# Attention's final projection in plain fp32 instead of rounded parts and rests

**Trace summary.** How to read it: one execution, slowest core, us unless ns; L and a number is a source line. 1 busy time by engine, 2 the same in 40 slices (tenths; PEclk the granted TensorE clock), 3 DMA queues, 4 the chain that set the end, 5 groups by cost and what they waited for, 6 DMA issues and landing times.

```text
span 1668.2 us, 26277 instructions
## 1 busy us (share of the span) xinstructions
PE 1397.1 (84%) x8792; PEld 834.6 (50%) x8793; DVE 1192.5 (71%) x1655; ACT 849.4 (51%) x1199; POOL 555.0 (33%) x600
## 2 busy tenths in 40 slices
PE   5631999999984899984549999999999999999996
PEld 2211888888874888884213333333333333333333
DVE  5766777777754455552638888888888888888871
ACT  2211333333323455552137776776776776777764
POOL 2100222222223666662013333333333333333360
PEclk9975999999995999997579999999999999999998
DMA  5612555555466555557755555656555656555510
GB/s 173 193 38 72 177 177 176 177 187 182 174 218 194 156 164 160 163 153 130 108 83 123 120 119 120 132 113 130 121 122 114 135 113 129 122 123 115 114 52 26
DMA packets 137076, 225.18 MB, mean 135 GB/s; under 512 B 17496, under 2 KB 98520, under 8 KB 130328
## 3 DMA queue, kind: packets, MB, share of 16 engines
q1 hardware_dynamic: 123928, 188.29, 44.1%
q0 software_dynamic: 13056, 35.67, 8.6%
HBM read 132.01 MB, written 90.18 MB: 133 GB/s over the span
## 4 chain that ended last, share of the span: by engine, by line
PE 41%; ACT 5%; DMA 2%; SPq 2%; DVE 1%; issue 1%; another core or an unknown queue 0%; DVEq 0%; ACTq 0%
PE at_ps_pv L1566 15%; PE at_ring L1554 11%; PE at_ring L1541 9%; ACT at_pt L1417 5%; PE at_ps_w L469 3%; PE at_ps_w L1584 2%; DMA at_stack<-at_top_part 1%; DVE at_top L1464 1%; PE at_ps_w L1594 1%; DMA at_stack<-at_o_unit 1%; PE at_ps_w L1577 1%; SPq L1302 0%; SPq L1322 0%; SPq L1324 0%; SPq L1285 0%
## 5 line engine op out<-in xcount | busy, mean ns | idle before, releaser
L1464 DVE TENSOR_REDUCE at_top<-at_ring 128x2 f32<-128x1024 f32 x512 | 623.1, 1221 | 136.4 <-PE at_ring L1541 127.1
L1417 ACT ACTIVATE at_pt<-at_ring 128x1024 f32<-128x1024 f32 x512 | 509.4, 1026 | 252.5 <-PE at_ring L1554 228.3
L1554 PE MATMUL at_ring<-at_stack 58*128 58x512 f32 x1024 | 251.0, 496 | 37.8 <-DMA at_stack<-at_top_part 21.0
L1566 PE MATMUL at_ps_pv<-at_pt,at_vx 128*32 128x512 f32 x2048 | 275.8, 611 | 5.3 <-ACT at_pt L1417 2.0
L1541 PE MATMUL at_ring<-at_stack 56*128 56x512 f32 x1024 | 232.8, 452 | 53.6 <-DMA at_stack<-at_o_unit 26.5
L1554 PEld LDWEIGHTS at_ring<-at_stack 58*128 58x128 f32 x1024 | 95.8, 185 | 270.4 <-issue 136.1
L1375 POOL COPY at_vx<-at_v_raw 128x256 f32<-128x256 f32 x64 | 25.2, 396 | 508.6 <-PE at_ps_pv L1566 485.6
L1541 PEld LDWEIGHTS at_ring<-at_stack 56*128 56x128 f32 x1024 | 99.7, 190 | 153.5 <-ACT at_pt L1417 96.1
L1023 POOL DMA_INDIRECT ex_xg<-scratch_xn,ex_stage x144 | 141.0, 979 | 81.2 <-POOL ex_stage L1017 49.5
L1384 POOL DMA_INDIRECT at_yg<-scratch_y,at_stage x128 | 122.7, 959 | 39.8 <-issue 31.1
L469 PE MATMUL sh_ps_gu<-sh_xh,sh_w_part 128*128 128x512 f32 x256 | 85.1, 404 | 38.2 <-DVE sh_xl L664 38.2
(11 more groups left out here) (187 smaller groups left out, 2315.5 us busy)
## 6 DMA issues: line engine op xcount, KB each, us to landing
scratch_qk<-sh_qk_part SPq DMA_DIRECT2D x128, 256.0 KB, 2.4
at_stack<-scratch_qk SPq DMA_DIRECT2D x128, 256.0 KB
scratch_y<-ex_y SPq DMA_DIRECT2D x72, 256.0 KB
at_stack<-scratch_qk SPq DMA_DIRECT2D x128, 128.0 KB
x_in<-in_x SPq DMA_DIRECT2D x16, 512.0 KB, 4.7
scratch_xn<-xn SPq DMA_DIRECT2D x16, 512.0 KB, 3.2
sh_part<-in_x SPq DMA_DIRECT2D x16, 512.0 KB, 4.3
scratch_v<-sh_v_out SPq DMA_DIRECT2D x16, 512.0 KB, 3.4
```

The costliest lines, as they stand in the source:

```text
L1417: nc.scalar.activation(pt[t][:, pi], ring[place["st", k] % RING][:], ACT.Exp, scale=float(HD) ** -0.5).then_inc(exp_ready, 1)
L1464: v.tensor_reduce(top[u % 2][:].rearrange("p (r c) -> p r c", r=2)[:, :, 4 * pi + t], ring[place["s", k] % RING][:], AX, ALU.max).then_inc ...
L1554: last = nc.tensor.matmul(ring[place["st", k] % RING][:, r, :], stack[1][b % 2][rows, 2 * q + pi, t * P:(t + 1) * P], stack[0][b % 2][rows ...
L1566: last = nc.tensor.matmul(ps_pv[32 * i:32 * i + 32, :], vx[:, t, 4 * (u % Q) + i, :], pt[t][:, i % 2, i // 2, :], start=(t == 0), stop=(t ...
```

**Timings so far.**

- median of 3 runs: 1663.29 us (1662.52 to 1668.54)
- profiled execution: 1669.88 us, span 1668.2 us
- busy over the span: TensorE 1397.1 (84%), VectorE 1192.5 (71%), ScalarE 849.4 (51%), GpSimd 555.0 (33%)
- busy in 1200 to 1400 us: TensorE 190.25, VectorE 175.32, ScalarE 141.47, GpSimd 70.95; granted clock 1.00
- busy in 1600 to 1669 us: TensorE 52.33, VectorE 27.96, ScalarE 35.28; granted clock 0.86
- turn and projection, median of one: L1594 273 ns x128, L469 280 ns x384, L1436 580 ns x32, L1488 692 ns x32, L1494 692 ns x32

**Computes.**

```python
xn = _layernorm(x)
q, k, v = heads of (xn @ qkv_w.T)          # 16 heads of 16 values
...
probs = softmax(where(block_mask, q @ k.T * SCALE, -inf))
out = (probs @ v).transpose(0, 2, 1, 3).reshape(B, N, D)
attn = out @ proj_w.T + proj_b             # the final projection, 256 x 256
...
return x + attn + moe_ffn(xn)
```

**Patch.** The outputs, once turned, are copied to SBUF as fp32 by ScalarE; VectorE's subtraction is gone. The final projection is 4 plain fp32 products a part in place of 12 fp32r products. The projection's weights are loaded as they are, and their split (one ScalarE copy, one VectorE subtraction in the shared stage) is gone.

```diff
-            sp.dma_start(proj_in[:], dram["proj_wT"].rearrange("(k p) d -> p k d", p=P)).then_inc(qkv_here, 16)
+            sp.dma_start(keep["proj"][:], dram["proj_wT"].rearrange("(k p) d -> p k d", p=P)).then_inc(qkv_here, 16)
...
-            nc.scalar.copy(keep["proj_part"][0][:], proj_in[:]).then_inc(qkv_high, 1)
...
-            dve.wait_ge(qkv_high, 2)
-            nc.vector.tensor_tensor(keep["proj_part"][1][:], proj_in[:], f32(keep["proj_part"][0][:]), ALU.subtract)
...
-        on_part = [sb(f"on_part{x}", [P, KD, N], F32R) for x in range(2)]
+        onT = sb("onT", [P, KD, N])
...
-            def high_on(b, c):
+            def take_turned(b, c):
                 act.wait_ge(on_in_psum, KD * b + c + 1)
                 if b >= 1:
                     act.wait_ge(fin_in_psum, 2 * b)
-                nc.scalar.copy(on_part[0][:, c, :], ps_w[:]).then_inc(on_high, 1)
+                nc.scalar.copy(onT[:, c, :], ps_w[:]).then_inc(onT_ready, 1)
...
-            def low_on(b, c):
-                dve.wait_ge(on_high, KD * b + c + 1)
-                v.tensor_tensor(on_part[1][:, c, :], ps_w[:], f32(on_part[0][:, c, :]), ALU.subtract).then_inc(on_low, 1)
-
...
-                    if name == "turn" and t in (1, 3):
-                        low_on(which, part_of)
-                    elif name == "final" and t in (1, 3):
+                    if name == "final" and t in (1, 3):
                         add_final(which, part_of)
...
-                taken[0] = on_low, KD * b + c + 1
+                taken[0] = onT_ready, KD * b + c + 1
 
             def final(b, o):
                 if o == 0:
-                    pe.wait_ge(on_low, KD * (b + 1))
+                    pe.wait_ge(onT_ready, KD * (b + 1))
                 work_free()
                 for t in (2 * o, 2 * o + 1):
-                    last = exact_products(
-                        nc, ps_w[:, (t % 2) * D:(t % 2 + 1) * D],
-                        [[on_part[x][:, c, t * P:(t + 1) * P] for x in range(2)] for c in range(KD)],
-                        [[keep["proj_part"][x][:, c, :] for x in range(2)] for c in range(KD)])
+                    for c in range(KD):
+                        last = nc.tensor.matmul(ps_w[:, (t % 2) * D:(t % 2 + 1) * D], onT[:, c, t * P:(t + 1) * P],
+                                                keep["proj"][:, c, :], start=(c == 0), stop=(c == KD - 1))
                 last.then_inc(fin_in_psum, 1)
                 taken[0] = fin_ready, 2 * b + o + 1
```

More of the change, by code:

```diff
@@ L492, in phase_shared @@
         wd_in = sb("wd_in", [P, KF, D])
-        proj_in = sb("proj_in", [P, KD, D])
         w_part = [sb(f"w_part{x}", [P, KD, 2, FS], F32R) for x in range(2)]
@@ L1258, in phase_attention @@
         ot_in_psum, rec_ready, on_ready = sem("ot_in_psum"), sem("rec_ready"), sem("on_ready")
-        on_in_psum, on_high, on_low = sem("on_in_psum"), sem("on_high"), sem("on_low")
+        on_in_psum, onT_ready = sem("on_in_psum"), sem("onT_ready")
         fin_in_psum, fin_ready = sem("fin_in_psum"), sem("fin_ready")
@@ L1449, in _ @@
                     if name == "turn" and t in (1, 3):
-                        high_on(which, part_of)
+                        take_turned(which, part_of)
             take_pv(U - 1)
             for c in range(KD):
-                high_on(B - 1, c)
+                take_turned(B - 1, c)
         @block.vector
@@ L1515, in _ @@
             take_o(U - 1)
-            for c in range(KD):
-                low_on(B - 1, c)
             for o in range(2):
@@ L1685, in build @@
         keep["qkv_part"] = [sb(f"qkv_part{x}", [P, sh.KD, 3 * sh.D], F32R) for x in range(2)]
-        keep["proj_part"] = [sb(f"proj_part{x}", [P, sh.KD, sh.D], F32R) for x in range(2)]
+        keep["proj"] = sb("proj", [P, sh.KD, sh.D])
         keep["qk_w"] = sb("qk_w", [P, sh.KD, 3 * sh.D])
```

**Effect.** The kernel needs nearly the same time, 0.46% more.

| | before | after |
|---|---|---|
| median of 14 runs each | 1667.44 us (1662.52 to 1670.23) | 1673.56 us (1670.52 to 1679.73) |
| ratio to before | | 1.0046, 95% interval 1.0031 to 1.0060: +7.7 us |
| profiled execution | 1669.88 us, span 1668.2 us | 1674.98 us, span 1673.2 us |
| busy in 1200 to 1400 us | PE 190.25, DVE 175.32, ACT 141.47 | PE 190.83, DVE 168.16, ACT 139.74 |

The kernel got slower by about half a per cent. The ratio is not that of the two medians, which lie 6.1 us apart; its interval, 5.2 to 10.0 us, holds both figures. The three runs known at the prediction had a median of 1663.29 us; over 14 runs the kernel before has 1667.44 us.

The account below looks back on a forecast made before the run. Attention between 900 and 1600 us was taken as bound by TensorE. Projection +5.5 us, subtractions nothing, tail cancelling, weights' split perhaps 0.5 us back: sum +5 us, 1668.3 us, range 1660 to 1675; within 0.5% 0.73.

Parts of the forecast that it names:

- the size of the two groups of products: Final projection part: twelve fp32r products take 1.61 us, eight fp32 passes about 1.80 us; 0.18 more, thirty times, 5.5 us.
- fp32 costs two passes at half rate: Projection products: each fp32 product takes two passes, as the pv products do; a pass of 256 columns costs about 0.215 us.
- A weight load that is not hidden, the rival on the slow side: In each fp32 pass a weight load isn't hidden, adding 10 us more; slower by over 0.5% was given 0.17.
- VectorE's freed time gives nothing in the steady part: Steady part: VectorE's subtraction, 0.69 us twice a batch, fits in slack, so taking it off should give nothing.
- The rival, that this time would come back on the path: Subtractions hold up the score banks' ring; 1.4 us a batch returns: about -14 us, 1649 us; faster by over 0.5%: 0.10.
- Every nanosecond of the projection counts in full: Attention, 900 to 1600 us: what a final projection costs TensorE goes into the time in full, about 32 times.
- The tail cancels: Tail: two subtractions go (-1.4 us), but at half clock the products grow from 2.90 to 3.7 us, +0.8 twice.
- The split of the weights gives back 0.5 us: Start and end of the shared stage: dropping the split of the projection's weights may give back 0.5 us.

**Why the prediction was right in direction and place, and short in size.**

**The main cause.** TensorE's time in the final projection. Attention runs in units, four to a batch, and one of them holds the projection of a batch in two parts. In the steady part a projection part was twelve fp32r products of 256 columns, 117 ns from start to start, before the change, and is eight fp32 passes of 216 ns after it; in the chain of waits 1.61 us became 1.92 us. TensorE alone stands on the chain through that unit, so twice 0.32 us lengthened it from 13.46 to 14.07 us in each batch. With the products alone changed and VectorE's subtractions kept, the kernel was 11.7 us slower than before and that unit took 14.08 us; with fifteen fp32r products in place of twelve, a group of almost the same length, it was 11.7 us slower too and the unit took 14.14 us. So it is the length of the group and not its kind.

**The whole.** Forecast was 1668.3 us (1660 to 1675), 5.0 us above the median then known, with a change within 0.5% held likeliest. Measured was 1673.56 us, 1.0046 times the kernel before (1.0031 to 1.0060), by that ratio 7.7 us more. The range held the time and the direction of the sum was right, but the slowdown was put too low. The forecast time is 5.3 us too low; 4.2 us of that is the start, a median of three runs (1663.29 us) where 14 runs give 1667.44 us.

**The step that failed: the size of the two groups of products.** The prediction read the twelve products as 12 at about 127 ns and 0.09 us of fill. They are 12 at 117 ns and 0.20 us for entering and leaving the group. Both splits give the 1.61 us of the chain, but only the 0.20 us carries over to a group with fewer, longer passes. The average of 127 ns is what one gets by spreading the late start of the second product (0.22 us behind the first) over all of them: 1.40 us from the first start to the twelfth, over eleven steps. The eight passes were sized right at 0.215 us (measured 0.216) and then given only 0.09 us of edge, so the group was put at 1.80 us (1.81 by its own terms, 1.72 and 0.09) where it takes 1.92, and the difference at 0.18 where it is 0.32 us. Thirty times 0.32 is 9.6 us in place of 5.5; seen in the unit lengths it was 15 x 0.61, 9.1 us, inside the interval of the whole change (5.2 to 10.0 us). What makes up the 1.4 us between 9.1 and the 7.7 us of the ratio is not resolved; about 1 us of it may be the subtractions gone after the last unit.

**fp32 costs two passes at half rate: right.** It was read from the products of probabilities and values. The trace shows two records a product. At half clock each takes 427 ns where an fp32r product of the same 256 columns takes 213 ns, so an fp32 product takes as long as four fp32r products; at full clock it is 2 x 216 against 117 ns. The Trainium skill, "FP8 and Floating Point Precision", section TensorE Precision Notes, says that true fp32 takes four passes through the array; the trace agrees in time. The Trainium skill, "TensorE: Matmul & The Clock Gate", section Back-to-back issue gap, gives N/2.4 + 2.5 ns for an isolated gap; with each record counted as two passes of 256 columns, 512 for N, that makes an estimate of 216 ns, and the 216 ns measured here agree. The same section's figure for a sustained stream at that N, about 131 ns, was not met here. For the fp32r products of 256 columns the same formula makes 109 ns; here 117 ns were measured, and the measurement decides.

**A weight load that is not hidden, the rival on the slow side: no part.** It would have cost 10 us more. The loads of the fp32 passes take 190 ns each, and in the steady part a load starts when the pass before its own does (in one group, 2 ns after it), while passes start 216 ns apart: the loads run beside the passes.

**VectorE's freed time gives nothing in the steady part: right within what can be seen.** Two subtractions of 0.69 us a batch went. The unit in which they stood took 12.88 us before, 12.83 us with the subtractions alone gone and 12.79 us with the whole change, in the mean; the medians are 12.83, 12.85 and 12.81 us. The means differ by single units of about 12.4 us, of which there are five among 28 in the two kernels without the subtractions and three among 56 in the four with them. Whether the freed time brings those is not shown; at most it is about 1.5 us in the kernel. With the subtractions alone gone the kernel took 1664.71 against 1666.39 us, and the interval of the ratio (0.9971 to 1.0002) touches no change. The rival, that this time would come back on the path and make the kernel 14 us faster, had no part.

**Every nanosecond of the projection counts in full: right for additions only.** 0.64 us more of projection a batch gave 0.61 us, and 0.70 us more (six fp32r products of 0.117 us) gave 0.68 us. But 0.94 us less gave back 0.56 us: with eight fp32r products the kernel was only 7.5 us faster by the ratio (medians 1657.63 and 1666.39 us), since an exponential of ScalarE, 1.03 us, came onto the chain between the two parts. The kernel before stands near the point where the pace passes from ScalarE to TensorE in that unit.

**The tail cancels: about right.** The tail is the stretch from the last marking transpose (the small transpose of the row maxima, one a unit) to the end. Of the forecast -1.4 us for the subtractions, -1.0 us showed when they alone were gone (38.96 against 39.93 us). The products at half clock grew from 2.90 to 3.75 us, as forecast. That the second part then ran at full clock (1.99 us) in the profile after was not foreseen; the whole tail is 0.4 us shorter in that profile. These are single profiles, and where the half clock falls moves them: with the subtractions kept beside the fp32 products the tail took 41.6 us, though the second part ran at full clock there too.

**The split of the weights gives back 0.5 us: not seen.** The first marking transpose of attention stands at 813.59 us before and 814.45 us after, and in the four other kernels between 811.64 us (with the split) and 814.44 us (with the split); 813.69 with it and 813.70 us without it are also among them. What the split is worth is lost in that spread and stays open.

**What to carry to other kernels.**

Before twelve short products are exchanged for eight longer passes, read the start to start time inside the group and the edges apart: the mean over the group hides a fixed cost that does not shrink with the number of products. One fp32 product of 256 columns (2 x 216 ns) in place of three fp32r products (3 x 117 ns) is a loss for TensorE, at half clock too (2 x 427 against 3 x 213 ns). So plain fp32 can be expected to pay only where the engines that make the rests are on the path, which no kernel here shows; look there first, with a kernel that drops the rests alone. Near a balance of two engines price savings and additions separately.

**What the runs showed of the hardware.**

- A group of products that use all 128 rows, placed between products that use 56 or 58 rows on each half of the array, cost 0.10 us more before its second product started and 0.09 us more before the next half-row product started than a product inside the group. It is the same for fp32r (0.117 us from start to start inside, 0.22 us from the first to the second, 0.21 us from the last to the next product) and for fp32 (0.216, 0.32 and 0.31 us). The Trainium skill, "TensorE: Matmul & The Clock Gate", Part 3, section The mechanism, says that a weight load overlaps with running matmuls only when their row groups differ. Inside these groups it was not so: the twelve loads of a part use all rows, take 188 ns each and start about 0.117 us apart, and all but the first run beside a product on the same rows; there the measurement decides. What makes the edges is open; no run here took them apart.
- From the half clock to the full clock an fp32 pass of 256 columns went from 427 to 216 ns, an fp32r product from 213 to 117 ns. So the exchange costs 8 x 427 - 12 x 213 = 0.86 us a part at half clock and 0.32 us at full clock.
- After 1600 us stretches of half clock of 3 to 17 us fell at other places in each profiled execution (from 1615 and from 1656 us before, from 1660 us after). The last unit with a turn took 13.45 to 13.50 us in the three profiles without one in it, 14.49 us with 3.4 us of half clock, and 15.67 and 15.95 us with 6.8 us of it. Unit lengths over many batches were steadier than totals: the projection's unit stayed within 13.41 and 13.74 us before and within 14.06 and 14.10 us after.
